# The third stage's elu: relu of the negated value and exponential on ScalarE, one fused operation on VectorE

## The chip, the cores and the metric

The program runs on one core of a Trainium2 chip. The core has five engines that work through their own instruction lists at the same time and wait for each other by semaphores: TensorE (PE, matrix products, with its weight loads shown apart as PEld), VectorE (DVE), ScalarE (ACT), GpSimd (POOL) and SyncE (SP, which issues the transfers). The metric is the device time of one launch in microseconds (us); lower is better. Times of the kernel before come from three runs, durations and waits from one profiled execution.

## The reference

The input x has 64 graphs of 128 nodes with 256 features, and there is one adjacency matrix for all. Four graph layers follow each other, each as `x = x + layer(relu(layernorm(x)))`. The change lies in the third, which is cut here to what matters:

```python
def _gat_heads(x, adj, W, a):
    Wh = einsum('bnf,hfo->bhno', x, W)
    e = leaky_relu(f1 + f2, 0.01)            # f1, f2: Wh times the halves of a
    attn = softmax(where(adj > 0, e, NEG_INF), axis=-1)
    return einsum('bhnm,bhmo->bhno', attn, Wh)
h = jax.nn.elu(_gat_heads(enc_inputs, adj, W_heads, a_heads))      # 4 heads of 256
h = transpose(h, (0, 2, 1, 3)).reshape(B, N, -1)
out = _gat_heads(h, adj, W_out[None], a_out[None])[:, 0]
out = jax.nn.elu(out)
ffn = maximum(out @ w1 + b1, 0.0) @ w2 + b2
y = layernorm(ffn + out) * ln_gamma + ln_beta
```

The function elu gives x where x is above 0 and exp(x) - 1 elsewhere. It is applied twice in this layer: to the results of the four heads, and to the result of the output head.

## The kernel before

The whole of x stays in on-chip memory. The 64 graphs are worked off in 32 groups of two. Each of the four layers is a stage of its own, and all engines finish one before the next begins. In the third stage (`step2`, one function for each engine) every engine runs one step per t, and a step works on five groups at once, each one at another place of the layer: group t (f: scores and projections of the four heads), t-1 (m: the four heads' attention products and their elu), t-2 (o2: the product with the output weights), t-3 (l: the output head, its elu and the first feed-forward product), t-4 (e: the second feed-forward product and the layernorm). Steps in which f and l both have a group are t = 3 to 31, which is 29 steps; at the beginning and the end of the stage some parts are missing. There is no planner: each engine does its work in the order in which the code of its `step2` is written, and an instruction that waits holds up all behind it on its engine.

Parts and lines that matter (line numbers are the profile's):

- A head's attention product is written by TensorE (`head`, L1373) into PSUM bank 3 or 4. ScalarE's `exp_head` (L996) writes exp of it to `em`, a tile of 128x512 fp32 with two buffers. VectorE's `elu_head` does `min(em, 1) - 1` in place (L692) and then `max(bank, em)` (L694). ScalarE's `high_head` (L1003) and VectorE's `low_head` (L699) split the result into two fp32r parts for the output product (L1386).
- The output head's result (`attend_last`, L1436, bank 7) goes through the same three operations: exp on ScalarE (L1074, into `em3`), L788 and L792 on VectorE. Then L795 and L797 split it, and TensorE's `first_ffn` (L1447) reads it.
- After L1447 comes `uT`, a relu with bias on ScalarE (L1101), and on VectorE its split (L810, L812), the layernorm's last parts (L817, L825), a copy (`wh`, L719) and `hT_lo` (L723). TensorE's `features` (L1347) of the next step waits for `hT_lo`.
- TensorE's `project(0)` and `project(1)` (L1360) write banks 1 and 2. ScalarE empties the banks by `project_out` (L990). `project(1)` may write bank 1 only when `project_out(0)` has copied it.
- ScalarE's order in the middle of a step: `high_head(0)`, `p3T` (L1065), `high_head(1)`, `exp_scores(0)` (four exps, L1015), the exp of `em3` (L1074), `exp_scores(1)` (four exps), `project_out(0)`, `project_out(1)`, `exp_head(2)`, `h` (L296, two), `exp_head(3)`, `high_head(2)`, `uT` (L1101).
- TensorE's order there: `project(0)`, `attend_last`, `head(2)`, `out_product(2)`, `head(3)`, `project(1)`, `first_ffn`, `out_product(3)`.

Of the kernel before, what the change touches and what calls it, by code (L numbers as in the profile page):

```python
# [17 lines left out]
ALU = mybir.AluOpType  # L18
ACT = mybir.ActivationFunctionType
# [4 lines left out]
KC = D // N  # L24
G = 2
# [39 lines left out]
def positive(n):  # L65

    return not isinstance(n, int) or n > 0


def build_program(nc, x, adj, L0_gnn_Wq, L0_gnn_bq, L0_gnn_Wk, L0_gnn_bk, L0_gnn_Wv, L0_gnn_bv, L0_gnn_Wo,  # L70
# [10 lines left out]
    with ctx:  # L81
        def sb(name, shape, dt=FP32):
            return ctx.enter_context(nc.sbuf_tensor(name, shape, dt))

        def sem(name):
            return ctx.enter_context(nc.semaphore(name))
# [65 lines left out]
        em = sb("em", [N, 2, KC, GD // 2])  # L152
# [56 lines left out]
        bank = [ctx.enter_context(nc.psum_tensor(f"bank{i}", [N, 512], FP32)) for i in range(8)]  # L209
# [5 lines left out]
        em3, uT = (probs[:, i].rearrange("p (k c) n -> p k c n", k=KC) for i in (2, 3))  # L215
        outT = probsT[:, 2].rearrange("p (k c) n -> p k c n", k=KC)
# [139 lines left out]
        whs_full = sem("whs_full")  # L356
        whs_ready = sem("whs_ready")
        hd2_full = sem("hd2_full")
        hd2_exp = sem("hd2_exp")
        hd2_elu = sem("hd2_elu")  # L360
        hd2_hi = sem("hd2_hi")
# [10 lines left out]
        pT3_full = sem("pT3_full")  # L372
        pT3_ready = sem("pT3_ready")
        at3_full = sem("at3_full")
        at3_exp = sem("at3_exp")
        at3_elu = sem("at3_elu")
        u_full = sem("u_full")
# [129 lines left out]
        def _(dve):  # L507
# [175 lines left out]
            def step2(at):  # L683
                f, g, p = at.group(0)
                m, gm, pm = at.group(1)
                o2, go, po = at.group(2)
                l, gl, pl = at.group(3)
                e, ge, pe_ = at.group(4)

                def elu_head(i):  # L690
                    dve.wait_ge(hd2_exp, gm * 4 + i + 1)
                    nc.vector.tensor_scalar(em[:, i % 2], em[:, i % 2], 1.0, -1.0, ALU.min, ALU.add).then_inc(hd2_elu, 1)  # L692
                    dve.wait_ge(hd2_elu, gm * 8 + 2 * i + 1)
                    nc.vector.tensor_tensor(em[:, i % 2], bank[3 + i % 2][:, :].rearrange("p (k n) -> p k n", k=KC), em[:, i % 2],  # L694
                                            ALU.max).then_inc(hd2_elu, 1)

                def low_head(i, gm):
                    dve.wait_ge(hd2_hi, gm * 4 + i + 1)
# [54 lines left out]
                if m:  # L753
                    elu_head(0)
# [12 lines left out]
                if m:  # L767
                    elu_head(1)
# [16 lines left out]
                    low_head(1, gm)  # L785
                if l:
                    dve.wait_ge(at3_exp, gl + 1)
                    nc.vector.tensor_scalar(em3[:, :, :, :], em3[:, :, :, :], 1.0, -1.0, ALU.min, ALU.add).then_inc(at3_elu, 1)  # L788
                    dve.wait_ge(at3_elu, gl * 2 + 1)
                    if positive(gl):  # L790
                        dve.wait_ge(y_full, gl)
                    nc.vector.tensor_tensor(outT[:, :, :, :], bank[7][:, :].rearrange("p (k c n) -> p k c n", k=KC, c=G),  # L792
                                            em3[:, :, :, :], ALU.max).then_inc(at3_elu, 1)
                    dve.wait_ge(at3_elu, gl * 2 + 2)
                    nc.vector.tensor_copy(outT_hi[:, :, :, :], outT[:, :, :, :]).then_inc(outT_ready, 1)  # L795
                    dve.wait_ge(outT_ready, gl * 2 + 1)
                    nc.vector.tensor_tensor(outT_lo[:, :, :, :], outT[:, :, :, :], outT_hi[:, :, :, :].bitcast(FP32),  # L797
                                            ALU.subtract).then_inc(outT_ready, 1)
                if f:
                    normalise(0)  # L800
                if m:
                    elu_head(2)
# [39 lines left out]
            if PHASES > 2:  # L842
                dve.wait_ge(pre[1].x, NG)
                run_steps(dve, NG, step2, deepest=4)
# [45 lines left out]
        def _(act):  # L890
# [91 lines left out]
            def step2(at):  # L982
                f, g, p = at.group(0)
                m, gm, pm = at.group(1)
                o2, go, po = at.group(2)
                l, gl, pl = at.group(3)
# [5 lines left out]
                def exp_head(i):  # L992
                    act.wait_ge(hd2_full, gm * 4 + i + 1)
                    if i >= 2 or positive(gm):
                        act.wait_ge(hd2_lo, gm * 4 + i - 1)
                    nc.scalar.activation(em[:, i % 2], bank[3 + i % 2][:, :].rearrange("p (k n) -> p k n", k=KC),  # L996
                                         ACT.Exp).then_inc(hd2_exp, 1)

                def high_head(i, gm):
                    act.wait_ge(hd2_elu, gm * 8 + 2 * i + 2)  # L1000
                    if positive(gm):
                        act.wait_ge(wo2_full, gm * 4 - 3 + i)
                    nc.scalar.copy(headsT_hi[:, i].rearrange("p k c n -> p k (c n)"), em[:, i % 2]).then_inc(hd2_hi, 1)  # L1003
# [26 lines left out]
                if o2:  # L1030
                    high_head(3, go)
# [12 lines left out]
                if m:  # L1044
                    exp_head(0)
# [6 lines left out]
                if m:  # L1052
                    exp_head(1)
                    if not positive(gm):
                        act.wait_ge(w_lo, 3)
# [3 lines left out]
                if m:  # L1059
                    high_head(0, gm)  # L1060
# [5 lines left out]
                if m:  # L1066
                    high_head(1, gm)
                if f:
                    exp_scores(0)
                if l:  # L1070
                    act.wait_ge(at3_full, gl + 1)
                    if positive(gl):
                        act.wait_ge(u_full, gl)
                    nc.scalar.activation(em3[:, :, :, :], bank[7][:, :].rearrange("p (k c n) -> p k c n", k=KC, c=G),  # L1074
                                         ACT.Exp).then_inc(at3_exp, 1)
                if f:
                    exp_scores(1)
                    project_out(0)
# [1 line left out]
                if m:  # L1080
                    exp_head(2)
                n, gn, _ = at.group(-1)
# [30 lines left out]
            if PHASES > 2:  # L1113
                act.wait_ge(pre[1].x, NG)
                run_steps(act, NG, step2, deepest=4)
# [43 lines left out]
        def _(pe):  # L1159
# [174 lines left out]
            def step2(at):  # L1334
                f, g, p = at.group(0)
                m, gm, pm = at.group(1)
                o2, go, po = at.group(2)
                l, gl, pl = at.group(3)
# [26 lines left out]
                def head(i):  # L1365
                    if i < 2:
                        pe.wait_ge(pT2_ready, gm * 2 + 2)
                        pe.wait_ge(whs_ready, gm * 4 + 4)
                    else:
                        pe.wait_ge(hd2_elu, gm * 8 + 2 * (i - 2) + 2)  # L1370
                    for o in range(KC):
                        for c in range(G):
                            last = nc.tensor.matmul(bank[3 + i % 2][:, (o * G + c) * N:(o * G + c + 1) * N],  # L1373
                                                    whs[:, pm, c, i * D + o * N:i * D + (o + 1) * N], probsT[:, c, i, :],
                                                    start=True, stop=True)
                    last.then_inc(hd2_full, 1)
# [80 lines left out]
                if m:  # L1457
                    for c in range(G):
                        pe.wait_ge(soft2n, gm * 4 + c * 2 + 2)
                        if positive(gm):  # L1460
                            pe.wait_ge(hd2_elu, gm * 8 - 2 + 2 * c)
                        for hh in range(H2):
                            last = nc.tensor.transpose(bank[3 + c][:, hh * N:(hh + 1) * N], probs[:, c, hh, :], ident)
                        last.then_inc(pT2_full, 1)
# [8 lines left out]
                if m:  # L1473
                    head(0)
                if l:
                    scores_last()
                if m:
                    head(1)
# [12 lines left out]
                if m:  # L1491
                    head(2)
# [11 lines left out]
            if PHASES > 2:  # L1504
                pe.wait_ge(pre[1].x, NG)
                pe.wait_ge(late_setup, LATE_DONE)
                run_steps(pe, NG, step2, deepest=4)
# [80 lines left out]
```

## Time and profile before

| | us |
|---|---|
| median of 3 runs | 1557.47 |
| lowest and highest | 1556.51, 1558.09 |
| profiled execution, its own time | 1557.43 |
| its span, first to last instruction | 1555.4 |
| TensorE busy (share of the span) | 1402.9 (90%) |
| VectorE busy | 1260.4 (81%) |
| ScalarE busy | 1021.1 (66%) |
| GpSimd busy | 364.0 (23%) |

The third stage takes roughly the stretch from 620 us to 1400 us. A busy share is a mean over the span. It does not tell which engine is waited for at a place; this is told by the waits and by the chain, that is, the work that ended last followed back from the end, at each step to what released it. One full step of the third stage takes 23.6 us. The row of an instruction in a timeline has its start, its duration, and in brackets how long the engine had been idle before it and whose result ended that. The rows of neighbouring instructions on one engine overlap a little, so that the distance of two starts tells what an instruction costs its queue.

### The profile page before, as it was taken

To read this page: it belongs to the slowest core of one execution; us is meant where nothing else is said; L and a number is where in the kernel's file an instruction comes from. 1 tells how busy PE (TensorE), PEld (TensorE's weight loads), DVE (VectorE), ACT (ScalarE), POOL (GpSimd) and SP (SyncE) were. 2 spreads that over 40 slices of the span, in tenths; PEclk is the share of its full clock that TensorE was granted. 3 is DMA by queue.
4 is the path that set the end of the run, shared out by engine and by line. 5 is a ranking of instruction groups with operands and counts; after the bars stand their busy time and mean duration, and the time that the engine had idled before them with its cause. 6 is when DMAs were issued, how large, how long until landed. Compare 5 with 4: busy or idle time off the path is not lost.

```text
span 1555.4 us, 36699 instructions
## 1 busy us (share of the span) xinstructions
PE 1402.9 (90%) x11709; PEld 1253.6 (81%) x11709; DVE 1260.4 (81%) x3006; ACT 1021.1 (66%) x3243; POOL 364.0 (23%) x683
## 2 busy tenths in 40 slices
PE   5789999999969997899999999999999999966776
PEld 4668888888859996689889889889898898955554
DVE  4877777777647775889999999999999999955887
ACT  3557888887745553777667667667667667624776
POOL 1122222222115663212212212112112111102332
PEclk8889999999978998999999999999999999986999
DMA  7500000000000000000000000000000000000112
GB/s 240 153 2 0 0 0 0 0 0 0 1 1 1 0 0 0 1 1 2 1 0 0 0 0 0 0 0 0 0 0 0 0 0 1 1 1 14 68 61 75
DMA packets 23745, 24.23 MB, mean 16 GB/s; under 512 B 1936, under 2 KB 23056, under 8 KB 23568
## 3 DMA queue, kind: packets, MB, share of 16 engines
q1 hardware_dynamic: 23696, 23.61, 4.9%
q8 instruction: 27, 0.44, 0.1%
q14 instruction: 22, 0.18, 0.0%
HBM read 15.21 MB, written 8.39 MB: 15 GB/s over the span
## 4 chain that ended last, share of the span: by engine, by line
PE 60%; DVE 16%; ACT 15%; issue 7%; DVEq 1%; POOL 1%; ACTq 0%; DMA 0%; SPq 0%; POOLq 0%
PE bank L1360 11%; ACT probs L907 9%; PE bank L1386 9%; PE bank L1373 7%; PE bank L1177 3%; PE bank L1447 3%; PE bank L1270 2%; PE bank L1261 2%; PE bank L1248 2%; PE bank L1436 2%; PE bank L1302 2%; PE bank L1314 2%; PE bank L1316 2%; PE bank L1315 2%; DVE negtop L629 2%
## 5 line engine op out<-in xcount | busy, mean ns | idle before, releaser
L907 ACT ACTIVATE probs<-bank,negtop 128x128 f32<-128x128 f32 x512 | 185.6, 414 | 47.6 <-DVE negtop L632 47.5
L280 POOL TENSOR_TENSOR var_eps<-mv,eps_tile 128x2 f32<-128x2 f32 x128 | 48.5, 379 | 560.2 <-DVE mv L268 560.2
L296 ACT ACTIVATE h<-x_all,shift,rstd 128x256 f32 (+1 forms) x256 | 139.8, 596 | 29.5 <-POOL shift L286 29.5
L1386 PE MATMUL bank<-wout_hi,headsT_hi 128*128 128x258 f32 x512 | 150.9, 295 | 0.0
L493 POOL TENSOR_TENSOR var_y<-mv_y,eps_tile 128x2 f32<-128x2 f32 x32 | 16.6, 518 | 570.9 <-DVE mv_y L775 570.9
L1386 PE MATMUL bank<-wout_lo,headsT_hi 128*128 128x258 f32 x512 | 144.5, 282 | 0.0
L1386 PE MATMUL bank<-wout_hi,headsT_lo 128*128 128x258 f32 x512 | 144.3, 282 | 0.0
L1373 PE MATMUL bank<-probsT,whs 128*128 128x128 f32 x1024 | 136.2, 276 | 0.0
L907 ACT ACTIVATION_READ_ACCUMULATOR probs<-bank,negtop 128x1 f32 x512 | 129.5, 253 | 0.0
L1373 PEld LDWEIGHTS bank<-probsT,whs 128*128 128x128 f32 x1024 | 124.5, 192 | 0.5
L1360 PE MATMUL bank<-wh_hi,hT_hi 128*128 128x512 f32 x256 | 107.3, 419 | 2.0 <-ACT probs L1009 1.4
L1219 PE MATMUL bank<-consts,probs 128*128 128x128 f32 x512 | 76.0, 282 | 32.1 <-DVE probsT L588 17.3
L1015 ACT ACTIVATE probs<-probs,negtop 128x128 f32<-128x128 f32 x256 | 99.4, 391 | 6.5 <-DVE negtop L706 6.5
L699 DVE TENSOR_TENSOR headsT_lo<-em,headsT_hi 128x512 fp32r<-128x512 f32 x128 | 101.6, 795 | 1.3 <-ACT headsT_hi L1003 0.3
L1386 PEld LDWEIGHTS bank<-wout_hi,headsT_hi 128*128 128x128 f32 x512 | 96.6, 189 | 7.4 <-issue 7.4
L1360 PE MATMUL bank<-wh_lo,hT_hi 128*128 128x512 f32 x256 | 102.0, 398 | 0.0
L1360 PE MATMUL bank<-wh_hi,hT_lo 128*128 128x512 f32 x256 | 102.0, 398 | 0.0
L282 POOL TENSOR_TENSOR rstd<-var_eps,pow_half 128x2 f32<-128x2 f32 x128 | 98.2, 768 | 10.0
L629 DVE TENSOR_REDUCE negtop<-bank 128x4 f32<-128x512 f32 x128 | 88.4, 690 | 12.1 <-PE bank L1270 12.1
L1386 PEld LDWEIGHTS bank<-wout_lo,headsT_hi 128*128 128x128 f32 x512 | 97.3, 190 | 0.0
L1386 PEld LDWEIGHTS bank<-wout_hi,headsT_lo 128*128 128x128 f32 x512 | 96.6, 189 | 0.0
L253 DVE BATCH_NORM_STATS2 st<-x_all 128x6 f32 (+1 forms) x256 | 95.0, 413 | 0.1
(231 smaller groups left out, 4651.8 us busy)
## 6 DMA issues: line engine op xcount, KB each, us to landing
x_all<-in_x SPq DMA_DIRECT2D x32, 256.0 KB, 2.8
out_x<-x_all SPq DMA_DIRECT2D x32, 256.0 KB, 2.1
wh<-in_L_gnn_W_heads SPq DMA_DIRECT2D x2, 512.0 KB, 7.6
a_heads<-in_L_gnn_a_heads SPq DMA_DIRECT2D x1, 1024.0 KB, 10.5
wout<-in_L_gnn_W_out SPq DMA_DIRECT2D x1, 1024.0 KB, 11.6
raw<-in_L_gnn_W SPq DMA_DIRECT2D x1, 512.0 KB, 5.4
ffn<-in_L_gnn_w SPq DMA_DIRECT2D x2, 256.0 KB, 7.8
consts<-in_shape_consts SPq DMA_DIRECT2D x1, 322.5 KB, 2.8
```

The source lines that it names most:

```text
L253: last = nc.vector.bn_stats(st[:, p, c, :], x_all[:, bass.ds(g * G + c, 1), :].rearrange("p a d -> p (a d)"))
L280: nc.gpsimd.tensor_tensor(var_eps[:, p, :], mv[:, p, :, 1], eps_tile[:, :], ALU.add).then_inc(s.norm, 1)
L282: nc.gpsimd.tensor_tensor(rstd[:, p, :], var_eps[:, p, :], pow_half[:, :], ALU.pow).then_inc(s.norm, 1)
L296: last = nc.scalar.activation(h[:, p, c, :], x_all[:, bass.ds(g * G + c, 1), :].rearrange("p a d -> p (a d)"), ACT.Relu, bias=shift[:, p, ...
L629: nc.vector.tensor_reduce(negtop0[:, r, :], bank[4 + r][:, :].rearrange("p (k n) -> p k n", k=4), AX.X, ALU.max, negate=True).then_inc(top ...
L699: nc.vector.tensor_tensor(headsT_lo[:, i].rearrange("p k c n -> p k (c n)"), em[:, i % 2], headsT_hi[:, i].rearrange("p k c n -> p k (c n) ...
L907: last = nc.scalar.activation(probs[:, r, i, :], bank[4 + r][:, i * N:(i + 1) * N], ACT.Exp, bias=negtop0[:, r, i:i + 1], scale=float(DH) ...
L1015: last = nc.scalar.activation(probs[:, c, hh, :], probs[:, c, hh, :], ACT.Exp, bias=negtop2[:, c, hh:hh + 1], accum_out=sum2[:, c, hh:hh + 1])
L1219: last = nc.tensor.transpose(bank[2 + r % 2][:, k * N:(k + 1) * N], probs[:, r, k, :], ident)
L1360: last = nc.tensor.matmul(bank[1 + half][:, :], src[:, k, c, :], w[:, k, 2 * half:2 * half + 2, :].rearrange("p h o -> p (h o)"), start=(k ...
L1373: last = nc.tensor.matmul(bank[3 + i % 2][:, (o * G + c) * N:(o * G + c + 1) * N], whs[:, pm, c, i * D + o * N:i * D + (o + 1) * N], probs ...
L1386: last = nc.tensor.matmul(bank[5 + c][:, 0:D + 2], src[:, i, o, c, :], w[:, k, :], start=(k == 0 and src is headsT_hi and w is wout_hi), s ...
```

## The change

exp(min(x, 0)) is the same as min(exp(x), 1). The kernel before takes exp first and the minimum on VectorE; the changed one makes r = relu(-x) on ScalarE, then exp(-r) on ScalarE, and one operation `max(em - 1, bank)` on VectorE. It does so for the four heads of a group and for the output head. In a full step VectorE has five 128x512 operations fewer and ScalarE has five more. Two semaphores (`hd2_neg`, `at3_neg`) make ScalarE's exp wait for its own relu, and the counts of `hd2_elu` and `at3_elu` are halved wherever they are waited for. The other stages, the tiles and the order of all other instructions stay.

```diff
                 def elu_head(i):
                     dve.wait_ge(hd2_exp, gm * 4 + i + 1)
-                    nc.vector.tensor_scalar(em[:, i % 2], em[:, i % 2], 1.0, -1.0, ALU.min, ALU.add).then_inc(hd2_elu, 1)
-                    dve.wait_ge(hd2_elu, gm * 8 + 2 * i + 1)
-                    nc.vector.tensor_tensor(em[:, i % 2], bank[3 + i % 2][:, :].rearrange("p (k n) -> p k n", k=KC), em[:, i % 2],
-                                            ALU.max).then_inc(hd2_elu, 1)
+                    nc.vector.scalar_tensor_tensor(em[:, i % 2], em[:, i % 2], -1.0, bank[3 + i % 2][:, :].rearrange("p (k n) -> p k n", k=KC),
+                                                   ALU.add, ALU.max).then_inc(hd2_elu, 1)
...
                     nc.scalar.activation(em[:, i % 2], bank[3 + i % 2][:, :].rearrange("p (k n) -> p k n", k=KC),
-                                         ACT.Exp).then_inc(hd2_exp, 1)
+                                         ACT.Relu, scale=-1.0).then_inc(hd2_neg, 1)
+                    act.wait_ge(hd2_neg, gm * 4 + i + 1)
+                    nc.scalar.activation(em[:, i % 2], em[:, i % 2], ACT.Exp, scale=-1.0).then_inc(hd2_exp, 1)
...
                     nc.scalar.activation(em3[:, :, :, :], bank[7][:, :].rearrange("p (k c n) -> p k c n", k=KC, c=G),
-                                         ACT.Exp).then_inc(at3_exp, 1)
+                                         ACT.Relu, scale=-1.0).then_inc(at3_neg, 1)
+                    act.wait_ge(at3_neg, gl + 1)
+                    nc.scalar.activation(em3[:, :, :, :], em3[:, :, :, :], ACT.Exp, scale=-1.0).then_inc(at3_exp, 1)
```

On ScalarE, from `exp_scores(0)` to `uT` of step 31 (the last full one, in which `h`, L296, has no group any more), the kernel before issues the rows below. `probs` without a bias stands for `em3`, which lies in the same memory, and so does `probsT` for `outT`.

```order
L1015 ACTIVATE probs,sum<-probs,negtop 128x128 x4
L1074 ACTIVATE probs<-bank 128x512
L1015 ACTIVATE probs,sum<-probs,negtop 128x128 x4
L990 COPY whs<-bank 128x512 x2
L996 ACTIVATE em<-bank 128x512 x2
L1003 CAST headsT_hi<-em 128x512
L1101 ACTIVATE probs<-bank,b_c 128x256 x2
```

The changed kernel has in the same place:

```order
L1016 ACTIVATE probs,sum<-probs,negtop 128x128 x4
L1075 ACTIVATE probs<-bank 128x512
L1078 ACTIVATE probs<-probs 128x512
L1016 ACTIVATE probs,sum<-probs,negtop 128x128 x4
L989 COPY whs<-bank 128x512 x2
L995 ACTIVATE em<-bank 128x512
L998 ACTIVATE em<-em 128x512
L995 ACTIVATE em<-bank 128x512
L998 ACTIVATE em<-em 128x512
L1004 CAST headsT_hi<-em 128x512
L1104 ACTIVATE probs<-bank,b_c 128x256 x2
```

One instruction (L1078) stands newly between the read of bank 7 and the four exps that precede `project_out`, and each `exp_head` has become two rows.

On VectorE, from the output head's elu to `elu_head(2)` of the same step, before:

```order
L788 TENSOR_SCALAR probs<-probs 128x512
L792 TENSOR_TENSOR probsT<-bank,probs 128x512
L795 CAST outT_hi<-probsT 128x512
L797 TENSOR_TENSOR outT_lo<-probsT,outT_hi 128x512
L710 RECIPROCAL rsum<-sum 128x4
L712 TENSOR_TENSOR probs<-probs,rsum 128x512
L692 TENSOR_SCALAR em<-em 128x512
L694 TENSOR_TENSOR em<-bank,em 128x512
```

and now:

```order
L790 SCALAR_TENSOR_TENSOR probsT<-probs,bank 128x512
L794 CAST outT_hi<-probsT 128x512
L796 TENSOR_TENSOR outT_lo<-probsT,outT_hi 128x512
L710 RECIPROCAL rsum<-sum 128x4
L712 TENSOR_TENSOR probs<-probs,rsum 128x512
L694 SCALAR_TENSOR_TENSOR em<-em,bank 128x512
```

The TENSOR_SCALAR rows are gone and the rows behind them are in their old order.

## Rows read from the trace of the kernel before

**Rows 1.** One full step: us; busy PE, PEld, DVE, ACT, POOL; granted clock; DMA
```profile
1022.45:1046.09 23.64, 23.16 (x173) 21.02 (x173) 22.41 (x52) 16.24 (x46) 4.32 (x7) 1.00 0.00 0
```

**Rows 2.** Waits from 640 to 1340 us: total us, times, longest
```profile
ACT probs L1101 <- PE bank L1447: 35.7, 28, 1.9
ACT probs L1074 <- PE bank L1436: 28.0, 29, 1.2
...
PE bank L1347 <- DVE hT_lo L723: 11.3, 28, 1.7
DVE uT_hi L810 <- ACT probs L1101: 9.3, 28, 1.0
```

**Rows 3.** Chain that ended last, 1039 to 1047 us: start, us, what
```profile
1039.60 1.46 PE bank L1447 x12
...
1041.45 0.48 ACT probs L1101
...
1041.96 0.44 DVE uT_hi L810
...
1045.36 0.69 DVE hT_lo L723
...
1046.09 0.94 PE bank L1347 x12
```

**Rows 4.** VectorE groups, 800 to 1250 us: count, busy us, mean ns, idle before
```profile
L694 DVE TENSOR_TENSOR em<-bank,em 128x512 f32<-128x512 f32 x76 | 52.6, 692 | 2.6
L692 DVE TENSOR_SCALAR em<-em 128x512 f32<-128x512 f32 x76 | 31.8, 419 | 0.0
...
L704 DVE SCALAR_TENSOR_TENSOR probs<-probs 128x512 f32<-128x512 f32 x38 | 25.5, 670 | 0.0
```

**Rows 5.** ScalarE groups, 800 to 1250 us
```profile
L1003 ACT CAST headsT_hi<-em 128x512 fp32r<-128x512 f32 x76 | 48.4, 637 | 10.3 <-DVE em L694 10.3
L996 ACT ACTIVATE em<-bank 128x512 f32<-128x512 f32 x77 | 45.6, 593 | 0.0
L990 ACT COPY whs<-bank 128x512 f32<-128x512 f32 x78 | 41.3, 585 | 0.0
```

**Rows 6.** Timeline of ScalarE in one full step: start, us, instruction, idle before
```profile
1029.94 0.37 ACT L1065 COPY p3T<-bank 128x256 f32<-128x256 f32 x1 [0.75 <-PE bank L1429]
...
1033.63 0.60 ACT L1074 ACTIVATE probs<-bank 128x512 f32<-128x512 f32 x1 [0.94 <-PE bank L1436]
1034.12 0.39 ACT L1015 ACTIVATE probs<-probs,negtop 128x128 f32<-128x128 f32 x1
...
1035.67 1.05 ACT L990 COPY whs<-bank 128x512 f32<-128x512 f32 x2
1036.61 0.60 ACT L996 ACTIVATE em<-bank 128x512 f32<-128x512 f32 x1
...
1039.23 0.62 ACT L1003 CAST headsT_hi<-em 128x512 fp32r<-128x512 f32 x1 [0.55 <-DVE em L694]
1041.08 0.84 ACT L1101 ACTIVATE probs<-bank,b_c 128x256 f32<-128x256 f32 x2 [1.23 <-PE bank L1447]
```

**Rows 7.** Timeline of TensorE's weight loads in that step, first load of `project(1)`
```profile
1036.55 0.19 PEld L1360 LDWEIGHTS bank<-wh_hi,hT_hi 128*128 128x128 f32 x1
```

**Rows 8.** Timeline of VectorE in that step
```profile
1040.38 0.69 DVE L694 TENSOR_TENSOR em<-bank,em 128x512 f32<-128x512 f32 x1
1040.98 0.68 DVE L699 TENSOR_TENSOR headsT_lo<-em,headsT_hi 128x512 fp32r<-128x512 f32 x1
1041.96 0.43 DVE L810 CAST uT_hi<-probs 128x512 fp32r<-128x512 f32 x1 [0.29 <-ACT probs L1101]
```

**Rows 9.** Chain that ended last, 1374 to 1376 us, near the stage's end
```profile
1374.23 0.61 ACT probs L1074
...
1374.86 0.44 DVE probs L788
...
1375.33 0.70 DVE probsT L792
```

More of the change, by code:

```diff
@@ L358, in build_program @@
         hd2_full = sem("hd2_full")
+        hd2_neg = sem("hd2_neg")
         hd2_exp = sem("hd2_exp")
@@ L374, in build_program @@
         at3_full = sem("at3_full")
+        at3_neg = sem("at3_neg")
         at3_exp = sem("at3_exp")
@@ L787, in step2 @@
                     dve.wait_ge(at3_exp, gl + 1)
-                    nc.vector.tensor_scalar(em3[:, :, :, :], em3[:, :, :, :], 1.0, -1.0, ALU.min, ALU.add).then_inc(at3_elu, 1)
-                    dve.wait_ge(at3_elu, gl * 2 + 1)
                     if positive(gl):
                         dve.wait_ge(y_full, gl)
-                    nc.vector.tensor_tensor(outT[:, :, :, :], bank[7][:, :].rearrange("p (k c n) -> p k c n", k=KC, c=G),
-                                            em3[:, :, :, :], ALU.max).then_inc(at3_elu, 1)
-                    dve.wait_ge(at3_elu, gl * 2 + 2)
+                    nc.vector.scalar_tensor_tensor(outT[:, :, :, :], em3[:, :, :, :], -1.0,
+                                                   bank[7][:, :].rearrange("p (k c n) -> p k c n", k=KC, c=G),
+                                                   ALU.add, ALU.max).then_inc(at3_elu, 1)
+                    dve.wait_ge(at3_elu, gl + 1)
                     nc.vector.tensor_copy(outT_hi[:, :, :, :], outT[:, :, :, :]).then_inc(outT_ready, 1)
@@ L996, in exp_head @@
                     nc.scalar.activation(em[:, i % 2], bank[3 + i % 2][:, :].rearrange("p (k n) -> p k n", k=KC),
-                                         ACT.Exp).then_inc(hd2_exp, 1)
+                                         ACT.Relu, scale=-1.0).then_inc(hd2_neg, 1)
+                    act.wait_ge(hd2_neg, gm * 4 + i + 1)
+                    nc.scalar.activation(em[:, i % 2], em[:, i % 2], ACT.Exp, scale=-1.0).then_inc(hd2_exp, 1)
                 def high_head(i, gm):
-                    act.wait_ge(hd2_elu, gm * 8 + 2 * i + 2)
+                    act.wait_ge(hd2_elu, gm * 4 + i + 1)
                     if positive(gm):
@@ L1369, in head @@
                     else:
-                        pe.wait_ge(hd2_elu, gm * 8 + 2 * (i - 2) + 2)
+                        pe.wait_ge(hd2_elu, gm * 4 + i - 1)
                     for o in range(KC):
@@ L1460, in step2 @@
                         if positive(gm):
-                            pe.wait_ge(hd2_elu, gm * 8 - 2 + 2 * c)
+                            pe.wait_ge(hd2_elu, gm * 4 - 1 + c)
                         for hh in range(H2):
```

## The prediction
> **What bounds the kernel now.** I first read the busy time of one full step of the third stage [rows 1]: of 23.64 us TensorE is busy 23.16, VectorE 22.41, ScalarE 16.24. So TensorE has 0.48 us free, VectorE 1.2 and ScalarE 7.4. The change takes work from the second and gives it to the third, and the first guess is that this must help. The waits [rows 2] say who is really waited for. TensorE waits once in a step, before `features` (L1347) for VectorE's `hT_lo`, 28 times for 11.3 us in all, 0.40 us each. That looks like a VectorE bound. But VectorE waits for ScalarE's `uT` at L810 (9.3 us, 28 times), and `uT` waits for TensorE's L1447 (35.7 us, 28 times). The chain [rows 3] closes the loop: TensorE ends L1447, ScalarE makes `uT`, VectorE runs from L810 at 1041.96 to the end of `hT_lo` at 1046.05 without a pause that another engine makes, and L1347 starts at 1046.09. None of the instructions in this run of VectorE is touched by the change, and what starts the run is TensorE itself. VectorE's spare 0.29 us just ahead of L810 [rows 8] shows that the work removed earlier in the step is not what holds it. So the 0.40 us can't be won back by relieving VectorE before L810, and a full step lasts as long as TensorE's own list plus whatever makes it wait.
>
> **VectorE's part.** Per elu L692 goes, and L694 becomes another two-input operation. L692 has a mean of 419 ns [rows 4]. In five elus a step VectorE sheds about 2.1 us of busy time. The fused operation with one input in PSUM has no row at this size. The nearest are the same operation on SBUF inputs, L704 with 670 ns, and the two-input operation with PSUM, L694 with 692 ns [rows 4]; I take 0.69. The upper bound is that it costs as much as the two rows that it replaces, 0.42 + 0.69 = 1.11 us; at 0.69 it saves VectorE all of L692. Below I show that even 1.11 would hardly reach TensorE.
>
> **ScalarE's part.** Each elu has now a relu from PSUM and an exp from SBUF. The relu costs what the exp from PSUM did, 0.593 us (L996), or 0.585 by the copy from PSUM (L990) [rows 5]. For the exp from SBUF at this size the nearest row is the cast of the same tile, L1003, 0.637 us; the lower bound is 0.593. The exp waits for the relu on its own engine, so the usual overlap of the two is lost. The overlap is about 0.11 us: L1074 lasts 0.60 and the next instruction starts 0.49 after it [rows 6]. From an end to the start of what waits for it I count 0.03 us (L1074 ends at 1374.84, L788 starts at 1374.86; L788 ends at 1375.30, L792 starts at 1375.33 [rows 9]). A full pair so costs ScalarE's queue 0.59 + 0.03 + (0.637 - 0.11) = 1.15 us where the one exp cost 0.49. That is 0.66 more, five times a step: 3.3 us of the 7.4 that are free. The function of the engine changes between exp, cast and relu in every step already [rows 6], with no longer gap, so I add nothing for switching.
>
> The Trainium skill ("ScalarE: Activation LUTs", What ACT_TABLE_LOAD costs) prices an activation with immediate scale and bias at 186 ns plus 0.833 ns an element, and an overlap of 93 ns between neighbours. For 512 elements this is an estimate of 613 ns whether the source is PSUM or SBUF, where this trace has 593 (L996) and 637 (L1003). By the page a pair would cost 0.64 us more than the one exp, and the sum below would be 0.6 us smaller in all.
>
> **Where ScalarE's time is free, and where not.** What counts is the free time between two points at which TensorE hands over work, not the sum.
> - Start of the step to L1074: two pairs, 1.32 us. ScalarE idles 0.75 us before L1065 and 0.94 us before L1074 [rows 6], 1.69 in all, so it still waits for TensorE at L1074. Cost: nothing, hidden by TensorE's `out_product` and `project(0)`.
> - From L1074 to `project(1)`: one pair, at `em3`. L1074 starts when TensorE has ended `attend_last` (L1436), at 1033.63. Then come four exps and `project_out(0)`, which starts at 1035.67 and ends 0.585 later, at 1036.25 [rows 5, 6]. TensorE's first weight load of `project(1)` (L1360), which may not run before this copy has emptied bank 1, is at 1036.55 [rows 7]. With 0.03 to 0.04 us from release to start the slack is 0.26 to 0.27, and up to 0.29 where the copy is a short one; I use 0.28. The pair puts 0.66 into this stretch. TensorE therefore has to wait 0.66 - 0.28 = 0.38 us. Nothing can be done earlier: the copy stands behind the pair in ScalarE's order, and the pair starts with TensorE's own result.
> - From `project_out(0)` to `uT` (L1101): two pairs, `exp_head(2)` and `exp_head(3)`, 1.32 us, together with the 0.66 before it 1.98 us. ScalarE idles 0.55 and 1.23 us there [rows 6], 1.78 in all. TensorE's L1447, for which `uT` waits, is now itself 0.38 us later, so 2.16 us are free. ScalarE is ready some 0.2 us before `uT`. Cost: nothing more.
>
> **What the wait does to the step.** L1360, L1447, `uT`, VectorE's run and `features` follow each other with no slack but 0.29 us of VectorE's before L810, and that is on a side branch: `exp_head(3)`'s elu. VectorE ended it at 1041.07 before [rows 8]. Now: second half of the pair `exp_head(3)`. Its start was 1038.08 [rows 6], plus 1.32 for the two earlier pairs gives 1039.40; relu and exp end at 1040.66; the fused operation then at 1041.38 (start 1040.69, 0.69 long), `low_head(2)` 0.60 later at 1041.98. `uT`'s end moves from 1041.92 to 1042.30. So VectorE is still waiting for it, with 0.3 us left. If the fused operation took 1.11 us, VectorE would be free at 1042.4, which adds 0.1 us a step. TensorE's delay of 0.38 thus passes on to `features` whole, and the 0.40 us wait there stays as it is. A full step becomes 0.38 us longer. Its bounds: the pair adds 0.62 (exp 0.593) to 0.73 (exp 0.68, end to start 0.04), the slack is 0.26 to 0.30; that gives 0.32 to 0.47 us.
>
> **The sum.** There are 29 steps in which both `em3` and `project(1)` exist (t = 3 to 31; L1074 waits 29 times in this stretch [rows 2]). 29 x 0.38 = 11.0 us; by the bounds 9.3 to 13.6. In the last steps 32 to 34 there are no projections, and TensorE waits for the output head's elu itself. Before: 0.61 + 0.03 + 0.44 + 0.03 + 0.70 from L1074's start to L792's end [rows 9], 1.79 in all. After: 0.60 + 0.03 + 0.64 + 0.03 + 0.69 = 1.99. That is 0.2 longer, three times: +0.6, between 0 and +1. In steps 0 to 2 and in 32 VectorE is at places on the chain and loses up to two L692 a step there; four steps by 2 x 0.34 is at most 2.7 us of gain, but each has a longer ScalarE pair ahead of it, and I take nothing. Stages 1, 2 and 4 are unchanged. In all 11.6 us. The profiled execution took 1557.43 us (span 1555.4 and 2.0 around it), which is the median of the runs within 0.04, so the forecast is 1569.0 us, 0.75% slower; its own range is 1565 to 1572.
>
> **Rivals.**
> 1. Faster: VectorE is the bound. For it speaks that it is busy 95% of a step and that TensorE waits for `hT_lo`. If it were, for instance because L810's wait for `uT` is partly a queue behind L699, relief would take away up to the whole wait of 0.40 us a step, 28 x 0.40 = 11.3 us: 1546 us. It decides as soon as VectorE reaches L810 after `uT`; in the rows it reaches it 0.29 us before. Against it also stands that the removed rows lie before the handover by TensorE.
> 2. No change: `project(1)` doesn't wait. It needs the pair to cost no more than 0.28 us over the single exp, or the copy's order in the trace to be looser than its semaphore says, or the wait to be taken up by the slack at `features`. Then only the 0.6 us at the end are left: 1558 us. Against it: even two rows with full overlap would add 0.48.
> 3. Much slower: the wait of ScalarE for its own result is dear, say 0.3 us instead of 0.03. Then `project(1)` waits 0.27 longer, and three pairs make `uT` later than TensorE's L1447: 1.98 + 0.81 - 1.78 = 1.01 us a step, 29.3 in all, 1587 us. It takes over from 0.12 us a wait on. Against it: every such gap in the rows, on VectorE's own results too, is 0.02 to 0.04 [rows 9].
> 4. The fused operation is slow (1.11 us) and the change so doesn't relieve VectorE at all: 0.1 us a step more, 1572 us. This lies at the edge of the forecast's own range.
>
> **How the numbers follow.** The forecast gets 0.74, rival 4 0.04, rival 3 0.06, rival 2 0.10, rival 1 0.06. The likeliest gives 1569 us. For the range I take its own, the halves of a stall that is only partly there (0.15 us a step gives 1562) and a somewhat dearer wait (0.6 us a step gives 1575): 1561 to 1576, which leaves out rival 1, most of 2 and the far part of 3. A change of this kernel under 0.2%, 3.1 us, can't be told from none. Faster 0.06, same 0.10, slower 0.84.
>
> **What the profile after would show.** Right: TensorE waits at L1360 for ScalarE's copy L989 about 29 times and 0.4 us each, a new row in the waits; the wait at L1347 stays near 0.40; the full step is 24.0 us; VectorE's idle time before the `uT` split grows or stays above 0; the second exp takes about 0.63, the fused operation about 0.69. Wrong: no wait at L1360 (rival 2), a shorter wait at L1347 with a step under 23.6 (rival 1), gaps of 0.1 us and more between the relu and the exp, with `uT` no longer waiting for TensorE (rival 3).

## The result and the profile after

| | before | after |
|---|---|---|
| median, us (4 runs each) | 1556.99 | 1570.39 |
| lowest and highest | 1554.97, 1558.09 | 1568.64, 1570.71 |
| ratio to before, 95% interval | | 1.0085, [1.0068, 1.0103] |
| span of the profiled execution | 1555.4 | 1568.7 |
| busy: TensorE, VectorE, ScalarE | 1402.9, 1260.4, 1021.1 | 1409.9, 1204.5, 1110.1 |

The changed kernel is slower by 13.4 us, 0.85%. VectorE works 56 us less, ScalarE 89 us more.

One full step of the kernel after, from one start of `hT_lo` to the next, in the columns of [rows 1]. TensorE and VectorE have each more free time than before, and the step is longer:

```profile
1027.06:1051.10 24.04, 23.45 (x176) 21.11 (x174) 20.73 (x47) 19.05 (x51) 4.28 (x7) 1.00 0.00 0
```

The waits of the kernel after from 640 to 1350 us. They answer to [rows 2]; L1104 is the old L1101, L1075 the old L1074, L1350 the old L1347, L1363 the old L1360 and L989 the old L990:

```profile
ACT probs L1075 <- PE bank L1439: 34.9, 28, 1.2
...
PE bank L1350 <- DVE hT_lo L723: 13.4, 29, 1.7
...
DVE uT_hi L809 <- ACT probs L1104: 10.0, 28, 0.4
PEld bank L1363 <- ACT whs L989: 9.7, 29, 0.6
ACT probs L1104 <- PE bank L1450: 8.4, 28, 0.3
```

The fourth row is the new one. In each of the 29 steps TensorE's weight load of `project(1)` waits for ScalarE's copy, 0.33 us by this view. The wait of ScalarE for TensorE before `uT` has shrunk from 35.7 to 8.4 us: what was free there is used up.

The timeline of ScalarE in one step of the kernel after, which answers to [rows 6]:

```profile
1038.98 0.60 ACT L1075 ACTIVATE probs<-bank 128x512 f32<-128x512 f32 x1 [1.25 <-PE bank L1439]
1039.61 0.63 ACT L1078 ACTIVATE probs<-probs 128x512 f32<-128x512 f32 x1
1040.14 0.39 ACT L1016 ACTIVATE probs<-probs,negtop 128x128 f32<-128x128 f32 x1
...
1041.68 1.05 ACT L989 COPY whs<-bank 128x512 f32<-128x512 f32 x2
...
1045.91 0.60 ACT L1004 CAST headsT_hi<-em 128x512 fp32r<-128x512 f32 x1
1046.82 0.84 ACT L1104 ACTIVATE probs<-bank,b_c 128x256 f32<-128x256 f32 x2 [0.30 <-PE bank L1450]
```

TensorE's weight loads at the end of that stretch, which answer to [rows 7]:

```profile
1042.29 0.19 PEld L1363 LDWEIGHTS bank<-wh_hi,hT_hi 128*128 128x128 f32 x1 [0.31 <-ACT whs L989]
```

From the start of the output head's first ScalarE instruction to this load it is 3.31 us (1038.98 to 1042.29), against 2.92 before (1033.63 to 1036.55). The exp starts 0.03 us after the relu's end, and the first exp of scores starts 1.16 us after the relu's start, where it was 0.49: the pair costs 0.67 more. This stretch alone has become 0.39 us longer.

VectorE's run from the `uT` split on, in the same step of the kernel after. It answers to [rows 8] and to VectorE's rows of [rows 3]:

```profile
1046.04 0.69 DVE L694 SCALAR_TENSOR_TENSOR em<-em,bank 128x512 f32<-128x512 f32 x1 [0.62 <-ACT em L998]
1046.64 0.69 DVE L699 TENSOR_TENSOR headsT_lo<-em,headsT_hi 128x512 fp32r<-128x512 f32 x1
1047.69 0.43 DVE L809 CAST uT_hi<-probs 128x512 fp32r<-128x512 f32 x1 [0.36 <-ACT probs L1104]
...
1049.96 0.88 DVE L824 SCALAR_TENSOR_TENSOR x_all<-probsT,rstd_y,x_all 128x256 f32 x2 [0.32 <-DVE probsT L816]
...
1051.10 0.68 DVE L723 TENSOR_TENSOR hT_lo<-bank,hT_hi 128x512 fp32r<-128x512 f32 x1
```

VectorE now idles 0.62 us for the second exp and 0.36 for `uT`. From the start of the split to the start of `hT_lo` it is 3.41 us. Before it was 3.40 in this kind of step [rows 3], but only 3.23 in every other one. The loop is unrolled over two steps, and in the other kind the pause before `x_all` (L825) was 0.15 us instead of 0.32. This is the timeline of the kernel before, one step earlier:

```profile
1018.49 0.43 DVE L810 CAST uT_hi<-probs 128x512 fp32r<-128x512 f32 x1 [0.28 <-ACT probs L1101]
...
1019.56 0.88 DVE L817 SCALAR_TENSOR_TENSOR probsT<-probsT,mv_y,gamma_row 128x256 f32<-128x256 f32 x2
1020.58 0.88 DVE L825 SCALAR_TENSOR_TENSOR x_all<-probsT,rstd_y,x_all 128x256 f32 x2
1021.38 0.42 DVE L719 COPY wh<-bank 128x258 f32<-128x258 f32 x1
1021.72 0.68 DVE L723 TENSOR_TENSOR hT_lo<-bank,hT_hi 128x512 fp32r<-128x512 f32 x1
```

After the change both kinds take 3.39 to 3.41. That is 0.17 us in every other step, 0.08 us a step on average. VectorE's waits at this place say the same; they count the pauses of 0.3 us and leave out those of 0.15. From 700 to 1340 us of the kernel before, then of the kernel after:

```profile
DVE x_all L825 <- DVE probsT L817: 4.0, 13, 0.3
```

```profile
DVE x_all L824 <- DVE probsT L816: 7.5, 24, 0.3
```

The cause can be read from VectorE's instructions in the second of the two unrolled steps. There the kernel before has

```order
L817 SCALAR_TENSOR_TENSOR probsT<-probsT,mv_y,gamma_row 128x256 x2
L825 ISA
L825 SCALAR_TENSOR_TENSOR x_all<-probsT,rstd_y,x_all 128x256
```

and the kernel after

```order
L816 SCALAR_TENSOR_TENSOR probsT<-probsT,mv_y,gamma_row 128x256 x2
L820 REGISTER_ALU
L824 ISA
L824 SCALAR_TENSOR_TENSOR x_all<-probsT,rstd_y,x_all 128x256
```

L820 is a register instruction that stands between the wait for L816's end and L824. It works out the count 2 ge + 2 for the semaphore `y_norm`. In the kernel before this number is the same as gl x 2, of which the waits on `at3_elu` were made earlier in the step. The change halved those counts, and the number is now made here, behind the wait. That the halved counts moved the instruction is read from the listings of the kernels; no run tests it by itself.

What the instruction costs stands in the trace, which also records register instructions and semaphore waits with their times; the views leave them out. In the short kind of step of the kernel before, VectorE has made the waits for `y_norm` and the bias before L817 starts, and one register instruction stands between L817's end and L825: 0.15 us of pause. In the long kind the register instruction of L821 waits for L817's end first, and the other two waits come behind it, three instructions in all: 0.32 us. In the kernel after there are three in both kinds, 0.31 and 0.32 us. In the steps outside the unrolled loop, where the counts are constants, there is none, and the pause is 0.04 us.

The third stage as a whole, from the end of the second stage's last operation on x to that of its own, went from 799.1 to 812.3 us in the two traces, +13.2. Between `hT_lo` of group 3 and of group 31 lie +12.9, in the fill before -0.6, in the drain behind +0.9. What lies outside the stage is the same within 0.2 us.

### The profile page after: what moved, and what is told of

Same layout as the page of the kernel before. It is cut to its first block, busy times and chain, and to the rows that moved or that the text cites. A ratio compares the mean times of both kernels' runs of the same rounds, so it can differ in the third digit from the quotient of the medians.

```text
span 1568.7 us, 36447 instructions
## 1 busy us (share of the span) xinstructions
PE 1409.9 (90%) x11709; PEld 1254.3 (80%) x11709; DVE 1204.5 (77%) x2846; ACT 1110.1 (71%) x3403; POOL 364.4 (23%) x683
## 4 chain that ended last, share of the span: by engine, by line
PE 54%; ACT 21%; DVE 15%; issue 8%; DVEq 1%; POOL 1%; ACTq 0%; DMA 0%; SPq 0%; POOLq 0%
PE bank L1363 12%; ACT probs L906 9%; PE bank L1389 6%; PE bank L1376 4%; ACT probs L1016 3%; PE bank L1180 3%; PE bank L1450 3%; PE bank L1273 2%; PE bank L1264 2%; PE bank L1251 2%; PE bank L1439 2%; PE bank L1317 2%; PE bank L1319 2%; PE bank L1318 2%; PE bank L1305 2%
## 5 line engine op out<-in xcount | busy, mean ns | idle before, releaser
L296 ACT ACTIVATE h<-x_all,shift,rstd 128x256 f32 (+1 forms) x256 | 139.4, 593 | 30.2 <-POOL shift L286 30.2
L694 DVE SCALAR_TENSOR_TENSOR em<-em,bank 128x512 f32<-128x512 f32 x128 | 88.1, 688 | 59.4 <-ACT em L998 59.4
L1363 PE MATMUL bank<-wh_hi,hT_hi 128*128 128x512 f32 x256 | 107.8, 421 | 5.8 <-ACT probs L1010 1.5
L699 DVE TENSOR_TENSOR headsT_lo<-em,headsT_hi 128x512 fp32r<-128x512 f32 x128 | 102.0, 798 | 1.4 <-ACT headsT_hi L1004 0.3
L1363 PE MATMUL bank<-wh_hi,hT_lo 128*128 128x512 f32 x256 | 102.0, 398 | 0.0
L1363 PE MATMUL bank<-wh_lo,hT_hi 128*128 128x512 f32 x256 | 101.8, 398 | 0.0
```

The source lines that it names most:

```text
L296: last = nc.scalar.activation(h[:, p, c, :], x_all[:, bass.ds(g * G + c, 1), :].rearrange("p a d -> p (a d)"), ACT.Relu, bias=shift[:, p, ...
L694: nc.vector.scalar_tensor_tensor(em[:, i % 2], em[:, i % 2], -1.0, bank[3 + i % 2][:, :].rearrange("p (k n) -> p k n", k=KC), ALU.add, ALU ...
L699: nc.vector.tensor_tensor(headsT_lo[:, i].rearrange("p k c n -> p k (c n)"), em[:, i % 2], headsT_hi[:, i].rearrange("p k c n -> p k (c n) ...
L1363: last = nc.tensor.matmul(bank[1 + half][:, :], src[:, k, c, :], w[:, k, 2 * half:2 * half + 2, :].rearrange("p h o -> p (h o)"), start=(k ...
```

## The experiments

All times are against runs of the kernel before on the same chip; its median lay between 1555.3 and 1558.4 in these sets of runs. The column "step" is the mean distance of 23 starts of `hT_lo` in the middle of the stage, taken from the timelines. "Stage" is the third stage as above.

| kernel | median, us | ratio, 95% interval | step, us | stage, us |
|---|---|---|---|---|
| before | | | 23.57 | 799.1 |
| after (the change) | 1570.39 | 1.0085 [1.0068, 1.0103] | 24.04 | 812.3 |
| fused_only | 1555.14 | 0.9979 [0.9969, 0.9988] | 23.65 | 796.9 |
| pairs_only | 1577.64 | 1.0121 [1.0104, 1.0138] | 23.99 | 816.9 |
| outhead_only | 1573.30 | 1.0099 [1.0082, 1.0116] | 24.04 | 813.6 |
| heads_only | 1556.31 | 0.9991 [0.9981, 1.0001] | 23.64 | 800.2 |
| reorder | 1554.83 | 0.9996 [0.9986, 1.0005] | 23.65 | 799.6 |
| mid1 | 1562.49 | 1.0041 [1.0027, 1.0055] | 23.82 | 806.3 |
| mid2 (one run) | 1579.02 | | 24.33 | 820.8 |
| early2 (one run) | 1556.69 | | 23.57 | 798.8 |
| before_hTlo | 1555.56 | 0.9982 [0.9972, 0.9991] | 23.41 | 797.6 |
| reorder_hTlo | 1556.21 | 0.9989 [0.9979, 0.9999] | 23.41 | 798.7 |
| before_both | 1543.69 | 0.9907 [0.9891, 0.9924] | 22.99 | 785.1 |
| reorder_both | 1545.38 | 0.9912 [0.9895, 0.9928] | 22.99 | 787.4 |

**The two halves of the change.** fused_only has VectorE's part and leaves ScalarE's exp single:

```diff
-                                         ACT.Relu, scale=-1.0).then_inc(hd2_neg, 1)
-                    act.wait_ge(hd2_neg, gm * 4 + i + 1)
-                    nc.scalar.activation(em[:, i % 2], em[:, i % 2], ACT.Exp, scale=-1.0).then_inc(hd2_exp, 1)
+                                         ACT.Exp).then_inc(hd2_exp, 1)
```

> VectorE's part of the change alone: the one fused operation, with ScalarE's single exp as before. The minimum is left out (positive values get exp(x) - 1). My theory: the work that VectorE sheds lies ahead of its wait for uT, so nothing is gained: 1557 us, within 2, and TensorE's wait at features stays near 0.40 us a step or grows a little, by up to 0.08 as in the changed kernel (then 1559). Rival (VectorE bounds the step and the change's loss hides a gain): faster, up to 0.40 us a step, 1546 us.

pairs_only has ScalarE's part, and VectorE's two operations as before (the diff is the ScalarE part of the change).

> ScalarE's part alone: relu and exp as two instructions in all five places, with VectorE's two operations kept. My theory: project(1) waits for ScalarE's copy as in the changed kernel, so at least its 1570 us; VectorE has no spare time now, and the elu of exp_head(3) comes 0.35 us later and then has 0.45 us more work, which makes it late for uT by some 0.1 to 0.2 us a step: 1573 to 1577 us. Rival (VectorE's rewritten operation causes the loss): 1557 us here.

Taking 2 us a step from VectorE gave 0.21%, 3 us by the medians and 2.2 us by the stage. None of it is in the full steps: they are 0.08 us longer (VectorE's run with the register instruction). The gain lies at the stage's two ends, by the marks of the stage 1.5 us in the fill and 2.6 in the drain, where TensorE has less to do and VectorE is on the chain. The forecast had bounded this at 2.7 in all and taken nothing; 4.1 is above that bound. VectorE waits for `uT` now 54.7 us in all, where it was 9.3, and TensorE still waits for `hT_lo`, with the longest total among what TensorE waits for. The waits of fused_only:

```profile
DVE uT_hi L809 <- ACT probs L1100: 54.7, 28, 2.0
...
PE bank L1346 <- DVE hT_lo L723: 13.3, 29, 1.7
```

So VectorE's load before `uT` isn't the bound of a full step: rival 1 is refuted. pairs_only has the whole loss, and its steps are as long as the changed kernel's or a little shorter (23.99 against 24.04). The expectation of 1573 to 1577 was met nearly (1577.6), but for another reason than it gave: VectorE wasn't late for `uT` in the full steps. The extra 6 us against the outcome of the full steps lie in the fill (+2.3) and the drain (+3.9), where the longer ScalarE pair and VectorE's two operations follow each other.

**Which of the five elus.** outhead_only changes the output head alone, heads_only the four heads alone.

> The change only for the output head (one of five elus a step). My theory: this pair alone stands between the read of bank 7 and project_out(0), so nearly the whole loss is here: 0.38 to 0.47 us a step, 1568 to 1571 us. Rival (the loss comes with ScalarE's total load, a fifth each): 1560 us.

> The change only for the four heads. My theory: these pairs lie in ScalarE's idle time before L1065, before L1074 and before uT: 1.32 us stand in the last stretch against 1.78 idle, so 1557 us, at most 1559. Rival (ScalarE's total load): 1567 us, four fifths of the loss.

One fifth of the added ScalarE work makes the whole loss, and four fifths make none that the medians show. By the stage heads_only is 1.1 us longer than the kernel before; its full steps have 1.6 us more, which is as much as the pause before `x_all` (L825) gained in every other step, 0.44 us where it was 0.32. Why it is longer there isn't known. The median of outhead_only, 1573.3, is 2 us above the expected range; its step is the changed kernel's, 24.04, and its stage 1.3 us longer than the changed kernel's, 0.5 of it in the fill and 0.7 in the drain, where the head elus on VectorE are not relieved here. The wait at `project(1)` is there 29 times in outhead_only and once in heads_only. First outhead_only, then heads_only, from 640 to 1340 us:

```profile
PEld bank L1362 <- ACT whs L990: 9.8, 29, 0.7
```

```profile
PEld bank L1362 <- ACT whs L990: 0.6, 1, 0.6
```

**ScalarE's queue there, without any elu.** mid1 and mid2 are the kernel before with one or two ScalarE instructions more behind the output head's exp, whose result nobody reads; early2 has the same two earlier in the step.

```diff
                                          ACT.Exp).then_inc(at3_exp, 1)
+                    nc.scalar.activation(spare[:, 0:512], consts[:, 0:512], ACT.Identity)
+                    nc.scalar.activation(spare[:, 512:1016], consts[:, 0:504], ACT.Identity)
```

> The kernel before with one more ScalarE instruction of 128x512 (a copy of constants to an unused tile) behind the output head's exp; nothing waits for it, VectorE's work is unchanged. My theory: it costs ScalarE's queue 0.53 us, of which 0.28 is free before project(1): 0.25 us a step in 29 steps, up to 0.33 with the slower run of VectorE: 1564 to 1567 us. Rival (the loss comes from the longer path to em3 and outT, not from the queue): 1557 us.

> The same with two such instructions. My theory: 1.05 us in the queue, 0.77 a step at project(1) and some more on the way to uT if both are late: 22 to 26 us, 1579 to 1583 us. Rival (path to em3): 1557 us.

> The kernel before with the same two unused ScalarE instructions, but behind the second copy of probsT, where ScalarE idles 3.1 us for TensorE. My theory: no cost, 1557 us within 2. Rival (total load of ScalarE): as in mid2, 20 us more.

The step grew by 0.25 us with one and by 0.75 with two (23.57, 23.82, 24.33), against 0.25 and 0.77 worked out. Of the first 0.53 us of queue time 0.28 is free, and the second, 0.52 us, lengthens the step by 0.5. The same two instructions where ScalarE idles for TensorE cost nothing (23.57). As whole kernels, mid1 is 7.2 us slower (1562.49 against 1555.34), under the lower end of 1564 because that run's kernel before was itself at 1555.3; mid2 and early2 are single runs. This shows the price and the slack without VectorE's rewritten operation and without a longer way to `em3`.

**The order on ScalarE.** reorder is the changed kernel with the second group of score exps ahead of the output head's pair:

```diff
                 if f:
                     exp_scores(0)
+                    exp_scores(1)
                 if l:
...
                 if f:
-                    exp_scores(1)
                     project_out(0)
```

> The changed kernel with exp_scores(1) moved ahead of the output head's relu and exp on ScalarE. My theory: project_out(0) then stands only one pair behind attend_last and no exps between: it is ready at about 1035.5 in the old step's times where TensorE needs the bank at 1036.3, so the wait at project(1) goes. outT's parts come some 0.7 us later than before, still 1.4 us ahead of first_ffn. The wait at features stays, so 1557 to 1559 us. Rival (ScalarE's total load of 19.6 us a step makes the loss, wherever it stands): 1570 us again.

The loss is gone with all ten instructions still there. ScalarE's timeline in reorder:

```profile
1032.88 0.39 ACT L1016 ACTIVATE probs<-probs,negtop 128x128 f32<-128x128 f32 x1
...
1033.26 0.58 ACT L1076 ACTIVATE probs<-bank 128x512 f32<-128x512 f32 x1
1033.88 0.63 ACT L1079 ACTIVATE probs<-probs 128x512 f32<-128x512 f32 x1
1034.42 1.05 ACT L989 COPY whs<-bank 128x512 f32<-128x512 f32 x2
```

ScalarE doesn't idle any more for `attend_last` before L1076, the 1.25 us it waited there are filled with score exps, and the copy follows the pair at once. But reorder isn't measurably faster than the kernel before either: 0.9996 [0.9986, 1.0005]. Its 1554.8 us lie 2 us below the expected range because the kernel before was at 1555.3 beside it; by the stage it is 0.5 us longer than the kernel before, with the register instruction's 0.08 us a step in it.

**What would make the step shorter.** The chain says that TensorE waits for VectorE behind `uT`. before_hTlo moves `hT_lo` of the next group ahead of L825 and L719, reorder_hTlo does the same in reorder:

```diff
                 if f:
-                    dve.wait_ge(hT2_high, g + 1)
-                    nc.vector.tensor_tensor(hT2_lo[:, :, :, :], bank[0][:, :].rearrange("p (k c n) -> p k c n", k=KC, c=G),
...
                     last.then_inc(yn_ready, 1)
+                n, gn, pn = at.group(-1)
+                if n:
+                    dve.wait_ge(hT2_high, gn + 1)
+                    nc.vector.tensor_tensor(hT2_lo[:, :, :, :], bank[0][:, :].rearrange("p (k c n) -> p k c n", k=KC, c=G),
```

> The kernel before, with VectorE's hT_lo of the next group moved ahead of the second half of the layernorm (L825) and of the copy wh (L719). My theory: hT_lo is then ready at about 1044.6 in the old step's times, ahead of the end of second_ffn (1045.6), so TensorE's wait at features of 0.40 us a step goes: about 0.4 us a step in 30 steps, 1544 to 1547 us, unless VectorE with 22.4 us of work in a step of 23.2 becomes late for another handover (then 1550). Rival (the wait at features only moves to the next handover by VectorE, right, before the scores): 1556 us.

> The same move of hT_lo, in the changed kernel with exp_scores(1) ahead of the output head's pair. My theory: the wait at features goes here too, and VectorE has 2 us less to do in a step, so it isn't late elsewhere: 1543 to 1546 us, equal to the other or up to 4 us faster. Rival (ScalarE, now 19.6 us in a step of 23.2, becomes late for TensorE or VectorE): 1550 us or more.

Both expectations failed in their size. before_hTlo has 0.16 us a step instead of 0.40, some 5 us in the full steps, of which 2.5 are given back in the fill and 1.0 in the drain; reorder_hTlo has the same 5 us in the full steps and gives 3.0 and 1.7 back, so that VectorE's 2 us of relief brought nothing. The wait moved on, as the rival said. TensorE reaches `features` earlier, and waits longer at the next handover, for `right` before the scores. A wait was there already: in the kernel before TensorE's weight loads wait at this place in every step, 0.24 us each. First the kernel before, then before_hTlo, from 640 to 1340 us:

```profile
PEld bank L1412 <- DVE right L746: 7.1, 29, 0.6
```

```profile
PE bank L1414 <- DVE right L742: 21.6, 30, 1.6
PEld bank L1414 <- DVE right L742: 20.5, 30, 1.5
...
PE bank L1349 <- DVE hT_lo L819: 1.0, 2, 0.5
```

before_both and reorder_both move `low_head(3)` (L699) behind `right` too, since nobody needs it so early:

```diff
-                if o2:
-                    low_head(3, go)
                 if f:
                     dve.wait_ge(f_full, g + 1)
...
+                if o2:
+                    low_head(3, go)
                 if l:
```

> before_hTlo, with VectorE's low_head(3) moved behind right (L742 there), for which TensorE waits before the scores 28 times for 18.8 us, 0.67 each. Theory: headsT_lo's 0.60 us lies in that chain, so 0.6 us a step of the wait goes, 28 x 0.6 = 17 us: about 1540 us, if VectorE with 22.4 us of work in a step of 22.8 isn't late elsewhere. Rival (VectorE is full, and the time comes back at another handover): 1550 us or more.

> The same move in reorder_hTlo (fused operation, relu and exp on ScalarE, exp_scores(1) ahead). Theory: VectorE has 2 us less a step here, so the wait before the scores goes whole and nothing comes back: 1538 to 1542 us. If VectorE is full in before_both, this one is faster than it by up to 10 us; if it isn't, both are equal within 2. Rival (ScalarE, 19.6 us of work a step, gets late): slower than before_both.

Both are faster than the kernel before by 0.9%, and their steps are equal, 22.99 us. The expected 1540 was missed by 4 us, and reorder_both's 1545.4 lies 3 us above its range of 1538 to 1542: the step fell by 0.42 against the hTlo kernels, not by 0.6, for TensorE still waits 6.8 us in all at this place. before_both:

```profile
PE bank L1414 <- DVE right L740: 6.8, 25, 0.6
```

VectorE is busy 22.3 of 23.0 us in before_both and is not late for TensorE elsewhere, so the 2 us that the changed kernel saves VectorE are worth nothing in a full step even here. By the stage reorder_both is 2.3 us longer than before_both, 1.2 of it in the fill and 1.0 in the drain.

## Why the prediction was right

- **VectorE's relief brings nothing:** right for the full steps (fused_only), with the place named by the chain. Wrong by 4.1 us at the two ends of the stage, where I had taken nothing of a bound of 2.7, and the bound was too low. In the changed kernel only 0.6 us of it remained in the fill, since the pair on ScalarE stands ahead of it there.
- **Price of the pair:** 0.66 worked out, 0.67 in the timeline. The exp from SBUF took 0.63 (0.637 taken), the wait for the own result 0.03, and the overlap was lost as forecast. By the Trainium skill ("ScalarE: Activation LUTs", What ACT_TABLE_LOAD costs) the estimate was 0.64, 0.03 too low. Its estimate of 613 ns for an activation from either source is between the 586 ns from PSUM and the 632 ns from SBUF that the groups of the kernel after show.
- **The wait at `project(1)`:** 0.38 worked out, 0.39 by the starts, in 29 steps. outhead_only, heads_only, mid1, mid2 and reorder show from five sides that this place and this order make it.
- **No further cost up to `uT`:** right. ScalarE was to be ready 0.2 us before `uT` and idles 0.30 there.
- **The wait at `features` stays at 0.40:** wrong by a little. It is 0.46 (13.4 us in 29), and VectorE's run before it is 0.08 us longer on average: 0.17 us in 12 steps, every other one of the 24 in the unrolled loop. This is the term that the sum lacked, 12 x 0.17 = 2.0 us. The step that failed is "None of the instructions in this run of VectorE is touched by the change": a register instruction came into it, and the listing of VectorE's instructions would have told so beforehand.
- **"TensorE waits once in a step":** wrong. Its weight loads also wait 0.24 us a step for `right` before the scores (7.1 us in 29, in both kernels). The sum didn't need this, since the change leaves that wait as it is. It matters for what comes after: it is the next handover, at which before_hTlo lost most of its gain.
- **The fused operation** takes 0.69 us, as the operation it replaces. Rival 4's price didn't come, and rival 3's neither.
- **The drain:** from the start of L1075 to the end of L790 the chain has 1.99 us, as worked out. Before it was 1.80 by [rows 9]; the forecast's terms add up to 1.81 and not to its 1.79. The drain as a whole became 0.9 us longer, against 0.6. The chain of the kernel after near the stage's end, which answers to [rows 9]:

```profile
1386.10 0.61 ACT probs L1075
...
1386.73 0.64 ACT probs L1078
...
1387.39 0.70 DVE probsT L790
```

The sum by the measured terms: the wait at `project(1)` 28 x 0.39 = 10.9 us; VectorE's longer run 2.0; together 12.9 between `hT_lo` of group 3 and of group 31; fill -0.6; drain +0.9; in all 13.2, as the two traces differ. The forecast had 11.6. The median came out at 1570.39 us, 1.4 above the forecast of 1569.0.

## What to carry to other kernels

When work moves from a full engine to one with a third of its time free, count the free time between two handovers, not the busy share: here 0.28 us was free in front of one copy, though ScalarE had 7.4 us free in a step. When an engine's result ends a wait, follow the wait back. Only the work between the engine's own last wait and that result was worth anything here: 2 us less on VectorE ahead of `uT` brought nothing in a full step, and the order of its work behind `uT` did. When a wait is taken away, look at once at the next handover to the same engine, for here this is where it reappeared (`features`, then the scores). When semaphore counts change, look where the register instructions for them went.

## What was not expected

A register instruction in the wrong place costs 0.17 us. In every kernel here in which the counts of `at3_elu` are halved (the changed kernel, fused_only, outhead_only, reorder) it stands behind the wait for `yn_ready` in both unrolled steps, VectorE's pause comes in 24 steps (7.5 us), and both kinds of step are equally long. In those in which they are not (before, pairs_only, heads_only, mid1, mid2, early2) it stands there in one of them, the pause comes in 12 to 15 steps (3.9 to 5.8 us, the most in heads_only, where it is longer), and steps of two lengths alternate, 23.47 and 23.66 us in the kernel before. VectorE's idle time before `uT` doesn't decide it: mid2 has 21.2 us of it and 13 pauses, the changed kernel 9.7 us and 24. In all ten kernels the records give 0.15 us with one register instruction behind the wait, and with three instructions 0.31 to 0.32 us, but for heads_only's 0.44. No run changed the register instruction alone, so the price rests on these records, and the reason why it moved on the listings.

The median of the kernel before differs by up to 3 us between sets of runs. In the traces of the kernels here a difference of that size lies in the first two stages: the end of the second is at 605.5 to 608.8 us, though their code is the same up to that point. The stage's own length is therefore the sharper measure of a change that touches one stage.
